# A two-layer graph kernel: last chunk in four parts, part four's linear step in plain float32, block 3 without a shift

### What does this kernel compute?

```python
def _L0_gnn_ref(input, adj, W, b):
    h = jnp.einsum('ni,oi->no', input, W) + b
    return adj @ h

def _L1_gnn_ref(x, adj, W, b):
    deg = adj.sum(axis=1)
    dis = (deg + EPS) ** (-0.5)
    a_norm = dis[:, None] * adj * dis[None, :]
    h = a_norm @ x
    return h @ W.T + b

x = _layernorm(x + _L0_gnn_ref(x, adj, L0_gnn_W, L0_gnn_b), axis=-1)
x = _layernorm(x + _L1_gnn_ref(x, adj, L1_gnn_W, L1_gnn_b), axis=-1)
```

### Which lines change?

The last chunk's products are done in four parts: rows of blocks 0 and 1 for both halves of the features, then rows of blocks 2 and 3 for both. The linear step of blocks 0 and 1 stands between part three and part four. Part four is not split: ScalarE makes one float32 copy, and blocks 2 and 3 take their second half as one plain float32 product each, with an unsplit copy of W that is loaded into a tile no longer in use. The last blocks get semaphores of their own and a written-out order on each engine. Block 3 is normalised on VectorE from its mean and reciprocal root, without a shift, and block 2's store is issued by ScalarE.

```diff
@@ -41,6 +41,7 @@
 DEG_EPS = 1e-8
 EARLY = 2
 SQUARE = 32
+PART = WIDE // 2
 QUADS = P // SQUARE
 assert EARLY == SPLIT and CH % RAW == 0 and CH % SPLIT == 0 and IB == JB
@@ -140,13 +141,31 @@
...
         last_lin = [lin[:, 0, :], lin[:, 2, :], gathered[:, 0, 0:F], gathered[:, 0, WIDE:WIDE + F]]
+        parts = [(0, 0), (0, 1), (1, 0), (1, 1)]
+        gath_last = deg_part[:, 0:PART]
+        w_last = deg_acc[:, 0:F]
+        def part(i, h):
+            return slice(h * WIDE + i * PART, h * WIDE + (i + 1) * PART)
         def half(t, s, h, n):
@@ -230,10 +249,13 @@
                 load_row_layer1(ROWS + 1, store=False)
                 with sp.Fori(ROWS + 2, 2 * ROWS) as g:
                     load_row_layer1(g, store=True)
+                sp.dma_start(w_last, w_t[LAYERS - 1, :, FH - 1, :]).then_inc(w_last_loaded, 16)
                 store_row(2 * ROWS - 2)
-                for b in range(IB):
+                for b in range(2):
                     sp.wait_ge(block_done, b + 1)
                     sp.dma_start(out_v[ROWS - 1, :, b, :], done[:, b, :]).then_inc(out_stored, 16)
+                sp.wait_ge(last_done, 1)
+                sp.dma_start(out_v[ROWS - 1, :, 3, :], done[:, 3, :]).then_inc(out_stored, 16)
                 sp.wait_ge(out_stored, 16 * (ROWS - 1 + IB))
             @block.scalar
@@ -335,22 +357,37 @@
                 g = 2 * ROWS - 1
                 act.wait_ge(lin_ready, IB * g)
-                for h in range(FH):
-                    act.wait_ge(half_summed, h + 1)
-                    nc.scalar.copy(gath_hi[:, h * WIDE:(h + 1) * WIDE],
-                                   half(gathered, g % 2, h, WIDE)).then_inc(half_hi_ready, 1)
-                for b in range(IB + 1):
-                    if b < IB:
-                        act.wait_ge(row_moments, IB * g + b + 1)
-                        nc.scalar.activation(root[:, 0, b:b + 1], mean_var[:, b, 1:2], ACT.Sqrt,
-                                             bias=eps[:, 0:1]).then_inc(root_ready, 1)
-                    if b == 0:
-                        act.wait_ge(out_stored, 16 * (ROWS - 1))
-                    else:
-                        act.wait_ge(shift_ready, g + b)
-                        nc.scalar.activation(done[:, b - 1, :], summed[:, b - 1, :], ACT.Identity,
-                                             bias=shift[:, b - 1:b], scale=rstd[:, b - 1:b]
-                                             ).then_inc(block_done, 1)
+                def split_part(q):
+                    act.wait_ge(part_summed, q + 1)
+                    nc.scalar.copy(gath_hi[:, part(*parts[q])],
+                                   gathered[:, g % 2, part(*parts[q])]).then_inc(part_hi_ready, 1)
+                def end_root_of(b):
+                    act.wait_ge(end_moments, b + 1)
+                    nc.scalar.activation(root[:, 0, b:b + 1], mean_var[:, b, 1:2], ACT.Sqrt,
+                                         bias=eps[:, 0:1]).then_inc(end_root, 1)
+                def end_normalise(b):
+                    act.wait_ge(end_shift, b + 1)
+                    nc.scalar.activation(done[:, b, :], summed[:, b, :], ACT.Identity,
+                                         bias=shift[:, b:b + 1], scale=rstd[:, b:b + 1]).then_inc(block_done, 1)
+                split_part(0)
+                split_part(1)
+                split_part(2)
+                act.wait_ge(out_stored, 16 * (ROWS - 1))
+                end_root_of(0)
+                act.wait_ge(part_summed, 4)
+                nc.scalar.copy(gath_last, gathered[:, g % 2, part(*parts[3])]).then_inc(part_copied, 1)
+                end_normalise(0)
+                end_root_of(1)
+                end_normalise(1)
+                end_root_of(2)
+                end_root_of(3)
+                end_normalise(2)
+                act.wait_ge(block_done, 3)
+                act.dma_start(out_v[ROWS - 1, :, 2, :], done[:, 2, :]).then_inc(out_stored, 16)
             @block.vector
             def _(dve):
@@ -549,35 +586,63 @@
                     last = nc.vector.tensor_tensor(rows[:, N // P - IB + b, :], rows[:, N // P - IB + b, :],
                                                    bias[:, 1, :], ALU.add)
                 last.then_inc(residual_ready, 1)
-                for h in range(FH):
-                    dve.wait_ge(half_hi_ready, h + 1)
-                    columns = slice(h * WIDE, (h + 1) * WIDE)
-                    nc.vector.tensor_tensor(gath_lo[:, columns], half(gathered, g % 2, h, WIDE),
-                                            gath_hi[:, columns].bitcast(F32),
-                                            ALU.subtract).then_inc(gath_lo_ready, 1)
+                def split_part(q):
+                    dve.wait_ge(part_hi_ready, q + 1)
+                    nc.vector.tensor_tensor(gath_lo[:, part(*parts[q])], gathered[:, g % 2, part(*parts[q])],
+                                            gath_hi[:, part(*parts[q])].bitcast(F32),
+                                            ALU.subtract).then_inc(part_lo_ready, 1)
+                def end_sum(b):
+                    dve.wait_ge(lin_ready, IB * g + b + 1)
+                    nc.vector.scalar_tensor_tensor(
+                        summed[:, b, :], last_lin[b], dis[:, N // P - IB + b:N // P - IB + b + 1],
+                        rows[:, N // P - IB + b, :], ALU.mult, ALU.add).then_inc(end_summed, 1)
+                def end_stats_of(b):
+                    dve.wait_ge(end_summed, b + 1)
+                    nc.vector.bn_stats(stats[:, b, :], summed[:, b, :]).then_inc(end_stats, 1)
+                def end_moments_of(b):
+                    dve.wait_ge(end_stats, b + 1)
+                    nc.vector.bn_aggr(mean_var[:, b, :], stats[:, b, :]).then_inc(end_moments, 1)
+                def end_rstd_of(b):
+                    dve.wait_ge(end_root, b + 1)
+                    nc.vector.reciprocal(rstd[:, b:b + 1], root[:, 0, b:b + 1]).then_inc(end_rstd, 1)
+                def end_shift_of(b):
+                    dve.wait_ge(end_rstd, b + 1)
+                    nc.vector.scalar_tensor_tensor(shift[:, b:b + 1], mean_var[:, b, 0:1], -1.0,
+                                                   rstd[:, b:b + 1], ALU.mult, ALU.mult).then_inc(end_shift, 1)
+                split_part(0)
+                split_part(1)
+                split_part(2)
                 dve.wait_ge(residual_ready, 1)
                 dve.wait_ge(rows_done, g)
-                for b in range(IB + 2):
-                    if b < IB:
-                        dve.wait_ge(lin_ready, IB * g + b + 1)
-                        nc.vector.scalar_tensor_tensor(
-                            summed[:, b, :], last_lin[b], dis[:, N // P - IB + b:N // P - IB + b + 1],
-                            rows[:, N // P - IB + b, :], ALU.mult, ALU.add).then_inc(row_summed, 1)
-                    if 1 <= b < IB + 1:
-                        dve.wait_ge(row_summed, IB * g + b)
-                        nc.vector.bn_stats(stats[:, b - 1, :], summed[:, b - 1, :]).then_inc(row_stats, 1)
-                    if 2 <= b < IB + 2:
-                        dve.wait_ge(root_ready, g + b - 1)
-                        nc.vector.reciprocal(rstd[:, b - 2:b - 1], root[:, 0, b - 2:b - 1]).then_inc(rstd_ready, 1)
-                    if 1 <= b < IB + 1:
-                        dve.wait_ge(row_stats, IB * g + b)
-                        nc.vector.bn_aggr(mean_var[:, b - 1, :], stats[:, b - 1, :]).then_inc(row_moments, 1)
-                    if 2 <= b < IB + 2:
-                        dve.wait_ge(rstd_ready, g + b - 1)
-                        nc.vector.scalar_tensor_tensor(shift[:, b - 2:b - 1], mean_var[:, b - 2, 0:1], -1.0,
-                                                       rstd[:, b - 2:b - 1], ALU.mult,
-                                                       ALU.mult).then_inc(shift_ready, 1)
+                end_sum(0)
+                end_stats_of(0)
+                end_moments_of(0)
+                end_sum(1)
+                end_stats_of(1)
+                end_rstd_of(0)
+                end_moments_of(1)
+                end_shift_of(0)
+                end_rstd_of(1)
+                end_shift_of(1)
+                end_sum(2)
+                end_stats_of(2)
+                end_sum(3)
+                end_moments_of(2)
+                end_stats_of(3)
+                end_moments_of(3)
+                end_rstd_of(2)
+                end_shift_of(2)
+                end_rstd_of(3)
+                dve.wait_ge(end_rstd, 4)
+                nc.vector.tensor_scalar(done[:, 3, :], summed[:, 3, :], mean_var[:, 3, 0:1], rstd[:, 3:4],
+                                        ALU.subtract, ALU.mult).then_inc(last_done, 1)
             @block.tensor
             def _(pe):
@@ -675,21 +740,39 @@
                     chunk(g, 1, k)
                 pe.wait_ge(hi_ready, CH * (g + 1))
                 pe.wait_ge(lo_ready, CH * (g + 1))
-                for h in range(FH):
```

(56 more changed lines are left out.)

### What did one profiled run look like?

One profiled execution on the slowest core, in us unless ns is written; L12 is line 12 of the kernel. 1 busy time (PEld: TensorE's weight loads), 2 busy tenths in 40 slices (PEclk: granted clock), 3 DMA queues, 4 the chain that ended last, 5 costly groups with the idle time before them and its releaser, 6 DMA issues.

```text
span 759.7 us, 9344 instructions
## 1 busy us (share of the span) xinstructions
PE 746.0 (98%) x3456; PEld 624.5 (82%) x3456; DVE 557.7 (73%) x591; ACT 324.3 (43%) x292; POOL 0.2 (0%) x4
## 2 busy tenths in 40 slices
PE   6999999999999999999999999999999999999996
PEld 5788888888888888888888888888888888888885
DVE  6899999888998989999799554735646455554644
ACT  5643634424353343533576344353442434334342
POOL 0000000000000000000000000000000000000000
PEclk9999999999999999999999999999999999999998
DMA  8954545545454464545456545465455645455410
GB/s 301 381 189 174 216 154 204 197 167 198 168 186 167 169 217 167 179 153 203 185 201 243 216 158 208 167 228 187 166 193 188 226 166 194 177 208 201 168 74 28
DMA packets 34084, 143.80 MB, mean 189 GB/s; under 512 B 8337, under 2 KB 16529, under 8 KB 17937
## 3 DMA queue, kind: packets, MB, share of 16 engines
q1 hardware_dynamic: 34064, 143.54, 52.4%
HBM read 139.26 MB, written 4.26 MB: 189 GB/s over the span
## 4 chain that ended last, share of the span: by engine, by line
PE 96%; DMA 1%; SPq 1%; ACT 1%; DVE 0%; issue 0%; DVEq 0%
PE gathered L587 90%; PE lin L616 6%; DMA raw<-adj_t 1%; SPq L210 0%; SPq L209 0%; ACT adj_hi L249 0%; DVE summed L564 0%; ACT done L351 0%; DVE stats L569 0%; PE gathered L616 0%; DVE mean_var L575 0%; ACT root L345 0%; SPq L212 0%; DVE rstd L572 0%; DVEq L563 0%
## 5 line engine op out<-in xcount | busy, mean ns | idle before, releaser
L362 DVE TENSOR_TENSOR adj_lo<-raw,adj_hi 128x2048 fp32r<-128x2048 f32 x126 | 288.3, 2289 | 146.2 <-ACT adj_hi L249 144.8
L249 ACT CAST adj_hi<-raw 128x2048 fp32r<-128x2048 f32 x126 | 241.2, 1914 | 316.0 <-PE gathered L587 290.8
L587 PE MATMUL gathered<-adj_hi,feat_hi 128*128 128x512 f32 x1024 | 256.6, 391 | 7.1 <-ACT adj_hi L297 6.0
L587 PE MATMUL gathered<-adj_hi,feat_lo 128*128 128x512 f32 x1024 | 255.9, 390 | 0.0
L587 PE MATMUL gathered<-adj_lo,feat_hi 128*128 128x512 f32 x1024 | 255.9, 390 | 0.0
L587 PEld LDWEIGHTS gathered<-adj_hi,feat_hi 128*128 128x128 f32 x1024 | 191.8, 189 | 46.7 <-ACT adj_hi L297 6.0
L587 PEld LDWEIGHTS gathered<-adj_lo,feat_hi 128*128 128x128 f32 x1024 | 192.8, 188 | 40.1
L587 PEld LDWEIGHTS gathered<-adj_hi,feat_lo 128*128 128x128 f32 x1024 | 192.8, 188 | 40.1
L375 DVE TENSOR_TENSOR deg_acc<-deg_acc,raw 128x2048 f32<-128x2048 f32 x48 | 109.6, 2283 | 0.0
L256 ACT CAST gath_hi<-gathered 128x1024 fp32r (+1 forms) x15 | 15.3, 1017 | 82.4 <-PE gathered L587 82.4
L410 DVE TENSOR_TENSOR gath_lo<-gathered,gath_hi 128x1024 fp32r<-128x1024 f32 x15 | 18.1, 1209 | 34.3 <-ACT gath_hi L256 34.3
(11 more groups left out here) (48 smaller groups left out, 157.3 us busy)
## 6 DMA issues: line engine op xcount, KB each, us to landing
raw<-adj_t SPq DMA_DIRECT2D x126, 1024.0 KB, 4.9
out<-done SPq DMA_DIRECT2D x7, 512.0 KB, 3.6
rows<-x SPq DMA_DIRECT2D x6, 512.0 KB, 10.2
raw<-adj_t SPq DMA_DIRECT2D x8, 256.0 KB, 4.7
rows<-x SPq DMA_DIRECT2D x8, 128.0 KB, 4.1
done<-w_t SPq DMA_DIRECT2D x1, 512.0 KB, 12.6
deg_four<-deg_turned SPq DMA_DIRECT2D x32, 2.0 KB, 1.6
out<-done SPq DMA_DIRECT2D x4, 128.0 KB, 1.7
```

The source lines that it names most:

```text
L249: nc.scalar.copy(adj_hi[:, k % SPLIT, :], raw[:, k % RAW, :]).then_inc(hi_ready, 1)
L362: nc.vector.tensor_tensor(adj_lo[:, k % SPLIT, :], raw[:, k % RAW, :], adj_hi[:, k % SPLIT, :].bitcast(F32), ALU.subtract).then_inc(lo_rea ...
L587: return nc.tensor.matmul(half(gathered, parity, h, WIDE), half(feat, k * JB + j, h, P), half(adjacency, k % SPLIT, j, WIDE), start=start, ...
```

### How long did it take before?

| | before |
|---|---|
| median of 3 runs | 761.22 us |
| profiled execution: its own time | 761.48 us |
| profiled execution: span | 759.7 us |
| TensorE busy | 746.0 us (98%) |
| VectorE busy | 557.7 us (73%) |
| ScalarE busy | 324.3 us (43%) |
| granted TensorE clock, mean | 0.997 |

### What was predicted before the run?

TensorE bounds to about 752 us, then the block chain through VectorE and ScalarE, then the last store. From sum 2 at 753.25, 2.05 + 0.5 + 0.4 reach 756.2, plus 2.1 store: 1.3 us less, 759.9 us (range 759.0 to 760.9).

### Did it help?

The edit hardly moved the run time (-0.19%).

The kernel after takes 760.16 us (median of 20 runs, 759.64 to 760.73), the kernel before 761.40 (20 runs, 760.83 to 763.46): ratio 0.9981, 95% interval 0.9974 to 0.9988, that is 0.9 to 2.0 us less. The profiled span went from 759.7 to 758.2 us. TensorE is busy for 746.3 us (98%), VectorE for 558.3, ScalarE for 324.9: as before.

What follows compares the result with a forecast made beforehand.

Steps and rivals of the forecast that it cites:

- the early blocks: Last chunk: blocks 0 and 1 are summed from 749.8 us on, while TensorE still works.
- TensorE's work: Last chunk: 66 products at 0.12 us, 7.9 us, bring TensorE to the plain products at 752.3 us.
- The price of a plain product: Blocks 2 and 3: between 0.36 and 0.7 us, so block 2 is ready near 752.9 to 753.2.
- The strongest way to slower: A plain float32 product holds TensorE 2 us; block 3's sum waits until 756.5; about 762.3 us; slower by over 0.2%: 0.07.
- What holds sum 2: ScalarE's copy, normalising block 0 and root 1 delay shift 1 on VectorE; sum 2 starts at about 753.25 us.
- From sum 2 to the last normalisation: Blocks 2 and 3: sums, statistics and moments 2.05 us, root and reciprocal 0.5, VectorE's normalisation 0.4, ending at 756.2.
- The store: End of the span: the last store takes the same 2.1 us; block 2's store ends about together with it.

### Why was the prediction right: the early blocks and a shorter last step, less what the stores take back?

The forecast was 759.9 us, 0.17% under the kernel before. Measured were 760.16 us and 0.19% (0.12 to 0.26). What follows is counted from the last chunk's first product to the end of the span: 15.33 us before, 14.28 us after (15.35 and 14.27 in a second profile of each). The last group's 512 rows are four blocks of 128, numbered 0 to 3. Each goes through sum, statistics, moments, root, reciprocal, shift, normalisation and store; sum 0 is the sum of block 0, and so on. Part four is the last quarter of the last chunk's products, for blocks 2 and 3.

**The cause.** Blocks 0 and 1 finish their linear step, and are summed, while TensorE still works on the others, and block 3 ends on VectorE without a shift. VectorE before, sums 0 and 1, sum 2 and the moments of block 3 (start us, length us):

```profile
752.20 0.87 DVE L564 SCALAR_TENSOR_TENSOR summed<-lin,dis,rows 128x256 f32<-128x256 f32 x2 [0.89 <-PE lin L616]
...
753.54 0.45 DVE L564 SCALAR_TENSOR_TENSOR summed<-gathered,dis,rows 128x256 f32<-128x256 f32 x1
...
755.98 0.16 DVE L575 BATCH_NORM_AGGREGATE mean_var<-stats 128x2 f32<-128x6 f32 x1
```

Sum 0 starts 752.20 − 744.37 = 7.83 us into the stretch before and 749.23 − 743.89 = 5.34 after, 2.49 us earlier. Sum 2 gains only 0.41 of that (9.17 to 8.76), because the change also gives VectorE and ScalarE a serial order, which takes 3.42 us from sum 0 to sum 2 where the interleaved order before took 1.34. But behind sum 2 VectorE has nothing of blocks 0 and 1 left to do: from its start to the end of block 3's moments it is 754.65 − 752.65 = 2.00 us instead of 756.14 − 753.54 = 2.60, 0.60 less. From there to the end of the last normalisation it is 755.63 − 754.65 = 0.98 instead of 757.57 − 756.14 = 1.43, 0.45 less, since block 3 has no shift and no longer stands behind two other normalisations on ScalarE. Together that is 1.46 us; the stores take 0.41 back, which leaves 1.05.

Runs show the sides. With part four put ahead of the linear step of blocks 0 and 1, and its copy on ScalarE ahead of root 0, sum 0 starts 1.44 us later and the stretch is 15.67 us: 1.39 more, worse than before the change. With the blocks that late but VectorE and ScalarE in the interleaved order, it is 14.65. So 0.68 of the 1.05 us can be had without part four's move, and the early start in serial order is only 0.37 us better. With the early blocks kept, but block 3's shift back and its normalisation on ScalarE, the stretch is 14.80 us: half of the gain hangs on that edit, which alone in the kernel before saved 0.06. The pieces need each other, and their shares do not add up; no run has the early blocks in the interleaved order throughout. The prediction had the first side, that the early blocks go under TensorE's work, and followed the serial order step by step; it did not see that the order spends most of the head start.

**TensorE's work: right.** Forecast were 66 products at 0.12 us, 7.9 us up to the first plain float32 product; it came at 7.91. The price of a plain product was given only as a range, 0.36 to 0.7 us. Two took 1.10 us with the last one's pipeline, in four rows; from the last row's 0.38 that makes (1.10 − 0.38) / 3 = 0.24 us a row, 0.48 a product. With part four and its copy put earlier, the same four rows took 1.03 us, which makes 0.43 a product. The strongest way to slower that was named, a plain product of 2 us, is far off. The Trainium skill, page "FP8 and Floating Point Precision", section "TensorE Precision Notes", says true float32 goes through the array in four passes. The trace agrees in size: 0.43 to 0.48 is 3.6 to 4 times the 0.12 of a rounded product, though it shows two rows for each product and not four.

**What holds sum 2: right in time, half right in cause.** The forecast put sum 2 8.88 us into the stretch (753.25 on the clock of the profile before), held by ScalarE's order: copy, normalise 0, root 1. It came at 8.76, and the chain of waits names those steps. But with root 1 taken first, sum 2 came only 0.14 us earlier and waited for the plain product. Two chains end within 0.15 us of each other there; a chain of waits shows the last one only.

**From sum 2 to the last normalisation: right.** Forecast 2.95 us, measured 755.63 − 752.65 = 2.98. VectorE's 0.41 us for the last normalisation and the missing shift belong to it. Put back on ScalarE behind block 2, block 3's normalisation ends 0.94 us later, and the stretch is 0.5 us longer. Put alone into the kernel before, VectorE's normalisation without a shift saved 0.39 us at that step but 0.06 at the end, since SyncE, busy with block 2's store, issued block 3's 0.25 us late.

**The store: the term that was mis-sized.** The forecast let the last store take the same 2.1 us as before. It took 758.17 − 755.63 = 2.54. Blocks 2 and 3 end 0.1 us apart, so two transfers of 128 KB are in flight at once, at the same 350 GB/s as one alone, and the later one lands 2.1 us after its issue instead of 1.7. With block 2's store left out it took 2.12 again and the stretch was 13.85 us. With the same two engines issuing but the stores a microsecond apart, as when block 3 is normalised on ScalarE, each landed in 1.7 us and it took 2.11. With both stores on SyncE it was 2.50, for another reason: block 3's was issued 0.3 us late, behind block 2's, and landed in 1.8. The prediction said that both stores end together and did not ask what they share.

**The plain float32 products** save little: with part four split like the others the stretch is 14.46 us, 0.18 more, because most of the split fits into VectorE's wait for root 1.

**The sum.** Forecast were 1.3 us; the stretch gave 1.05, namely 1.46 at the last normalisation, where 757.57 − 756.2 = 1.37 was forecast, less 0.41 in the stores, where nothing was. The medians differ by 1.24 us, with an interval of 0.9 to 2.0, and by 1.43 in a second set of runs (0.9978, interval 0.9969 to 0.9987). Whether anything beyond the 1.05 comes from the change stays open: it would have to lie ahead of the last chunk, whose start varies by over 1 us from profile to profile and averages 744.00 with the change and without. As far as the runs show, it is luck that the medians came nearer to 1.3 than the stretch did. The largest chance, 0.51, was given to a change within 0.2%; 0.19% is at that edge, and the interval does not say on which side it lies.

### What carries over to other kernels?

When the last pieces of a kernel are moved under the bottleneck engine, ask what order the helpers then follow: a serial order can eat most of the head start (2.1 of 2.5 us up to the third block here). Where the last two results are brought to end together, their stores meet on the same transfer engines; price the last store for the bytes in flight, not for its own. And for an edit at the end of a long kernel, measure from a fixed instruction to the end: that stretch repeated to 0.02 us here, in two profiles of each kernel, while the whole time of one kernel against itself read 1.0006.

### What did the runs show that I had not expected?

- A plain float32 product of 128x128 by 128x256 shows as two matmul rows, each with its own weight load of 0.19 us, and costs 0.43 to 0.48 us; the three rounded products that it replaces cost 0.36.
- A normalisation of 128x256 on VectorE, from SBUF with two per-row scalars, took 0.41 us, on ScalarE 0.60.
- Two stores of 128 KB, issued 0.1 us apart by ScalarE and SyncE, made the later one land 2.1 us after its issue instead of 1.7. With both on SyncE the second was issued 0.3 us late instead, and the end of the span came no more than 0.04 us nearer to the last normalisation.
